# Two cross-attention layers on one core: output projection ahead of a value product, store waits behind the block barrier

## The chip, the cores and the metric

The kernel runs on one core of a Trainium2 chip. The metric is the device time of one execution in microseconds (us). The engines are the tensor engine (PE), the vector engine (DVE), the scalar engine (ACT), the general engine (POOL) and the sync engine (SP), which issues most of the transfers (DMA). Each runs its own list of instructions in order, and they meet only through semaphores.

## What is computed

Batch B = 8, S = 512 positions, C = 640 channels, H = 20 heads of D = 32, a context of 77 rows of 1024 channels, of which the last 4 are image rows. Two layers of cross-attention with a residual:

```python
# layer 0
x = x + attend(x @ Wq.T, ctx @ Wk.T, ctx @ Wv.T) @ Wo.T + bo     # softmax over 77 rows
# layer 1: text rows and image rows apart
q = heads(x @ W_q)
probs_t = softmax(q . heads(text @ W_k) * scale)                   # 73 text rows
text_out = probs_t . heads(text @ W_v)
qsem = l2norm(probs_t . text)                                      # per head
fused = q . heads(ip @ W_k) * scale + 0.5 * qsem . l2norm(ip)      # 4 image rows
ip_out = softmax(fused) * mask . heads(ip @ W_v)
x = x + (text_out + ip_out) @ W_out + b_out
```

(In layer 0 the reference's own image weights multiply an empty slice, as the context has 77 rows.)

## The kernel before

**Two blocks.** `context_block` computes keys, values, image terms and the Gram matrices of the context for both layers, and stores them in DRAM. `attention_block` then runs 17 "halves", one for each batch of each layer (n = 0 to 16), the last of which only finishes batch 15. Each block holds one program for each engine. At the end of a block every engine passes a drain and a barrier (shown on line 123, where the context block is entered), so no engine begins the attention block before the last one has arrived.

**Precision.** Each fp32 operand of a projection is split in a high and a low part; a product of two is three matmuls (hi·hi, hi·lo, lo·hi, `PASSES`). A "piece" `(c, [k])` is the product of the output's channel tile c (of 5) with the input's channel tile k (of 5): three matmuls of 128x512. `project` (line 1261) issues them.

**The end of the context block.** SP stores keys (`kst`), values (`vst`) and the Gram matrices (`gst`) as they become ready, each on a semaphore: `k_out`, `v_out`, `g_out`, and `w1_out` for two split weights. At the end of its program (lines 303 to 310) it waits until all have landed. The attention block reads them from DRAM, and some of its tiles lie in SBUF where the staging tiles were.

**The start of the attention block.** DVE clears `key_bd` (line 1015, five memsets, semaphore `keys_zeroed`); SP loads the keys behind that, four copies for each group of four heads (line 771), then values, Gram matrix, bias and mask. POOL makes constants. PE begins with the query projection of batch 0 (15 matmuls for a tile, from `x_hl` and `wq_hl`, which the context block has filled in SBUF); ACT and DVE split it to `q_hl`, and the first scores (line 1180) need it and the keys of the first group.

**Slots.** A half has ten slots. Five groups (g = 0 to 4, four heads each) pass through a software pipeline: scores (lag 1 slot), transposes of the probabilities (line 1203, lag 4), Gram products (line 1219), and the value product (`values_product`, line 1238, lag 8), so the value products of groups 1 to 4 of a batch stand in slots 0, 2, 4 and 6 of the next half. `evac_o` and `split_o_lo` (lines 1008, 1020) split the product's output to `o_hl`, counted by `o_lo`; the output projection takes it from there, one input tile k for each group.

**The image path of a group.** DVE `context_product` and `context_norm`, POOL `ip_logits` (a power, line 824), DVE `ip_front`, an exponential on ACT, DVE `ip_back`, whose last step is a transpose (line 1107), and then `place_ip`: four copies on SP (line 793) that put the image probabilities into rows 96 to 99 of `pT`. The value product waits for them (`ip_in`).

**The last half (n = 16).** It has no batch of its own. In place of query projections PE runs the output projection of batch 15 in five banks, in pieces, by two tables: `TAIL_FIRST[slot]` stands ahead of the slot's Gram products and `TAIL_LAST[slot]` behind them. The slot's value product stands ahead of both. In slot 6, behind the fifth group's value product, come the last pieces, k = 4 of all five c. DVE then adds bias and residual (line 1158), and SP stores the outputs. A piece waits only for the `o_lo` of its k, and the first of a bank for the bank.

Of the kernel before, what the change touches and what calls it, by code (L numbers as in the profile page):

```python
# [16 lines left out]


# [1 line left out]

# [32 lines left out]
SLOTS = 10  # L53

PASSES = ((0, 0), (0, 1), (1, 0))


def program(nc, xT, ctxT, mask, L0_WqT, L0_WkT, L0_WvT, L0_WoT, L0_bo, L1_Wq, L1_Wk, L1_Wv, L1_Wkip, L1_Wvip,
            L1_Wo, L1_bo, outT):
    x1T = nc.dram_tensor("x1T", (B, C, S), F32, kind="Internal").ap()  # L60
    keys = [nc.dram_tensor(f"keys{i}", (G, P, 2, B, L), F32, kind="Internal").ap() for i in range(2)]
    values = [nc.dram_tensor(f"values{i}", (TOK, C), F32, kind="Internal").ap() for i in range(2)]
    values_ip = nc.dram_tensor("values_ip", (B * N_IP, C), F32, kind="Internal").ap()
    gram = nc.dram_tensor("gram", (B, L, L), F32, kind="Internal").ap()

    split_weights = [nc.dram_tensor(f"split_weights{i}", (P, 2, KC, C), F32, kind="Internal").ap() for i in range(2)]
    with ExitStack() as ctx:
        sb = lambda name, shape, dt: ctx.enter_context(nc.sbuf_tensor(name, shape, dt))
        wq_hl = sb("wq_hl", [P, 2, KC, C], F32R)
        wo_hl = sb("wo_hl", [P, 2, KC, C], F32R)  # L70

        with ExitStack() as early:
            craw = early.enter_context(nc.sbuf_tensor("craw", [P, KE, TOK], F32))
        x_hl = sb("x_hl", [P, 2, KC, S], F32R)
        context_block(nc, ctxT, [L0_WkT, L0_WvT, L1_Wkip, L1_Wvip, L1_Wk, L1_Wv],
                      {"wq0": L0_WqT, "wo0": L0_WoT, "wq1": L1_Wq, "wo1": L1_Wo}, xT[0], keys, values, values_ip, gram,
                      split_weights, wq_hl, wo_hl, x_hl, craw)
        attention_block(nc, [xT, x1T, outT], split_weights, [L0_bo, L1_bo], keys, values, mask, values_ip, gram,
                        wq_hl, wo_hl, x_hl)


def context_block(nc, ctxT, weights, later_weights, x0, keys, values, values_ip, gram, split_weights, wq_hl, wo_hl, x_hl, craw):

# [5 lines left out]
    KM = (G + 1) // 2  # L91
    VC = C // 2
    BANKS = 6
    K_RING = 3

    k_chunks = lambda j: [(j, 0, KM * P), (j, KM * P, C - KM * P)]
    v_chunks = lambda j: [(j, 0, VC), (j, VC, VC)]
# [25 lines left out]
    with ExitStack() as ctx:  # L123
# [30 lines left out]
        sq_done = sem("sq_done")  # L154
        u_ps = sem("u_ps")
        k_hi, k_lo = sem("k_hi"), sem("k_lo")
        k_out = [sem(f"k_out{i}") for i in range(K_RING)]

        v_cp = [sem(f"v_cp{e}") for e in range(2)]
        v_out = [[sem(f"v_out{e}{i}") for i in range(2)] for e in range(2)]  # L160
        kip_cp = [sem(f"kip_cp{e}") for e in range(2)]
        kipT_ps, kipT_hi, kipT_lo = sem("kipT_ps"), sem("kipT_hi"), sem("kipT_lo")
        norm_ps, norm_mx, norm_r = sem("norm_ps"), sem("norm_mx"), sem("norm_r")
        g_ps, g_cp, g_sc, g_out = sem("g_ps"), sem("g_cp"), sem("g_sc"), sem("g_out")
        w1_out = [sem(f"w1_out{i}") for i in range(2)]

# [14 lines left out]
        index = {u: i for i, u in enumerate(units)}  # L183
        kunits = [u for u in units if u[0] in (K0, K1)]
        vunits = [u for u in units if u[0] in (V0, V1, VIP)]
        kindex = {u: i for i, u in enumerate(kunits)}
        vindex = {u: i for i, u in enumerate(vunits)}
        jobs_end = {chunk: index[units_of(chunk)[-1]] + 1 for chunk in chunks}
# [73 lines left out]
        @block.sync  # L262
        def _(sp):
            def store_k(u):
                i = kindex[u]
                j, m, h = u
                sp.wait_ge(k_lo, i + 1)
                sp.wait_ge(k_hi, i + 1)
                dst = keys[0 if j == K0 else 1][m, :, :, h * NB_H:(h + 1) * NB_H].rearrange("p e b l -> p e (b l)")
                sp.dma_start(dst, kst[i % K_RING][:].bitcast(F32)).then_inc(k_out[i % K_RING], 16)  # L270

            def store_v(u):
                e, i = vindex[u] % 2, vindex[u] // 2
                j, t, c0 = u
                n = rows_of(j, t)
                sp.wait_ge(v_cp[e], i + 1)
                dst = values_ip if j == VIP else values[0 if j == V0 else 1][t * P:t * P + n, :]
                sp.dma_start(dst[:, c0:c0 + VC], vst[e][i % 2][0:n, :]).then_inc(v_out[e][i % 2], 16)

            for k in range(KE):  # L280
                load(sp, 0, loads[0], k, k + 1).then_inc(first_in[k], 16)
                load_ctx(sp, k)
            for chunk in chunks:
                for u in chunk_units[chunk]:
                    if u in kindex:
                        store_k(u)
                    elif u in vindex:
                        store_v(u)
                if chunk == k0b:
                    sp.wait_ge(g_cp, B)  # L290
                    sp.wait_ge(g_sc, B)
                    sp.dma_start(gram.rearrange("b r l -> r b l"), gst[:]).then_inc(g_out, 16)
                ip_next = {k0b: kipa, v0a: kipb, v0b: vipa, k1a: vipb}
                if chunk in ip_next:
                    load_ip(sp, ip_next[chunk])
                for i, what in enumerate((WQ1, WO1)):
                    if what in beside.get(chunk, []):

                        sp.wait_ge(w_hi, all_split(what))
                        sp.wait_ge(w_lo, all_split(what))  # L300
                        sp.dma_start(split_weights[i], (wq_hl, wo_hl)[i][:].bitcast(F32)).then_inc(w1_out[i], 16)

            for r in range(K_RING):
                sp.wait_ge(k_out[r], 16 * len(range(r, len(kunits), K_RING)))
            for e in range(2):
                for r in range(2):
                    sp.wait_ge(v_out[e][r], 16 * len(range(2 * r + e, len(vunits), 4)))
            sp.wait_ge(g_out, 16)
            for i in range(2):
                sp.wait_ge(w1_out[i], 16)  # L310

        @block.scalar
        def _(act):
# [263 lines left out]
                        ip_partials(ip, mps[ip == vipb]).then_inc(ip_ps, 1)  # L577


def attention_block(nc, xs, split_weights, bias, keys, values, mask, values_ip, gram, wq_hl, wo_hl, x_hl):  # L580


    PV_LAG = (6, 8)
# [4 lines left out]
    with ExitStack() as ctx:  # L588
# [32 lines left out]
        e = sb("e", [P, G, E_ROW])  # L621
# [124 lines left out]
        def store_out(sp, m, par, c, layer, source=None):  # L746
# [9 lines left out]
        tail_outs = [e[:, c, 0:S] for c in range(KC)]  # L756

        TAIL_FIRST = {0: [(0, [0])], 1: [(0, [1]), (1, [0])], 2: [(1, [1]), (2, [0])], 3: [(2, [1]), (3, [0])]}
        TAIL_LAST = {4: [(3, [1]), (0, [2]), (1, [2]), (2, [2]), (3, [2]), (4, [0, 1, 2])],
                     5: [(0, [3]), (1, [3]), (2, [3]), (3, [3]), (4, [3])]}  # L760

        def load_w1(sp, i, c):
# [71 lines left out]

        block = ctx.enter_context(nc.Block())

        @block.sync
        def _(sp):

            for g in range(G):  # L840
                sp.wait_ge(keys_zeroed, g + 1)
                load_keys(sp, 0, g, 0)
# [65 lines left out]
        def _(pool):  # L908
            for zeros in (val, gm):
# [5 lines left out]
            nc.gpsimd.affine_select(out=ident[:], in_=ident[:], compare_op=ALU.not_equal, fill=1.0, base=0,  # L915
                                    pattern=[[-1, P]], channel_multiplier=1).then_inc(consts, 1)

            nc.gpsimd.memset(e[:, :, NT * GL:E_ROW], 0.0).then_inc(consts, 1)

            def half(n, par, cur, prev, nxt):  # L920
# [465 lines left out]
```

## Time and profile before

| | us |
|---|---|
| median of 3 runs | 1275.45 (1275.0 to 1275.99) |
| the profiled execution | 1271.33 |
| its span, first to last instruction | 1269.5 |
| PE busy | 1235.3 (97%) |
| DVE busy | 744.0 (59%) |
| ACT busy | 630.4 (50%) |
| POOL busy | 445.9 (35%) |
| mean granted clock of PE | 0.996 |

PE is the engine that sets the time. The granted clock is a share of 2.4 GHz: 1.00 is that, 0.50 is 1.2 GHz. Times within the execution count from its first instruction. The context block ends at about 165 us, the last half begins at about 1220 us.

### The profile page before, as it was taken

To read this page: it belongs to the slowest core of one execution; us is meant where nothing else is said; L and a number is where in the kernel's file an instruction comes from. 1 tells how busy PE (TensorE), PEld (TensorE's weight loads), DVE (VectorE), ACT (ScalarE), POOL (GpSimd) and SP (SyncE) were. 2 spreads that over 40 slices of the span, in tenths; PEclk is the share of its full clock that TensorE was granted. 3 is DMA by queue.
4 is the path that set the end of the run, shared out by engine and by line. 5 is a ranking of instruction groups with operands and counts; after the bars stand their busy time and mean duration, and the time that the engine had idled before them with its cause. 6 is when DMAs were issued, how large, how long until landed. Compare 5 with 4: busy or idle time off the path is not lost.

```text
span 1269.5 us, 23614 instructions
## 1 busy us (share of the span) xinstructions
PE 1235.3 (97%) x7742; PEld 1029.4 (81%) x7742; DVE 744.0 (59%) x1363; ACT 630.4 (50%) x2013; POOL 445.9 (35%) x391
## 2 busy tenths in 40 slices
PE   8999988999999999999999999999999999999997
PEld 8999976777778777877788888888888888888865
DVE  4324357666566666665456666666666666666654
ACT  4223426444444444444656656555565555656541
POOL 1200015233332423233334453444535444354341
PEclk9999999999999999999999999999999999999999
DMA  6788622232231313135324221312313122121121
GB/s 234 250 304 289 248 55 55 63 101 74 70 98 55 99 46 113 47 104 156 104 80 137 56 91 42 87 30 57 91 42 89 27 68 79 43 89 32 52 78 43
DMA packets 105354, 123.08 MB, mean 97 GB/s; under 512 B 43579, under 2 KB 69163, under 8 KB 104975
## 3 DMA queue, kind: packets, MB, share of 16 engines
q1 hardware_dynamic: 101551, 104.80, 27.1%
q0 software_dynamic: 3680, 16.78, 3.8%
q8 instruction: 61, 1.00, 0.3%
q14 instruction: 62, 0.51, 0.1%
HBM read 82.95 MB, written 37.26 MB: 95 GB/s over the span
## 4 chain that ended last, share of the span: by engine, by line
PE 75%; DVE 4%; ACT 3%; issue 2%; DMA 1%; POOL 1%; SPq 0%; DVEq 0%; ACTq 0%; POOLq 0%
PE a_proj_ps L1261 39%; PE a_t_ps L1203 10%; PE a_s_ps L1180 10%; PE a_o_ps L1238 6%; PE a_t_ps L1219 5%; PE a_g_ps L1219 4%; ACT a_e L994 2%; DMA x1T<-a_outs 1%; PE a_s_ps L1261 1%; DVE a_o_hl L1020 1%; DVE a_prod L1066 1%; POOL x_hl L808 0%; DVE a_e L1036 0%; POOL a_e L816 0%; DVE a_row_max L1034 0%
## 5 line engine op out<-in xcount | busy, mean ns | idle before, releaser
L816 POOL TENSOR_TENSOR a_e<-a_e,a_den 128x616 f32<-128x616 f32 (+1 forms) x160 | 191.2, 1195 | 586.1 <-DVE a_den L1054 586.1
L1261 PE MATMUL a_proj_ps<-x_hl,wq_hl 128*128 128x512 f32 x1200 | 305.1, 398 | 3.4 <-PEq L123 3.2
L1261 PE MATMUL a_proj_ps<-a_o_hl,wo_hl 128*128 128x512 f32 x1155 | 295.4, 400 | 5.6 <-DVE a_o_hl L1020 5.6
L1261 PEld LDWEIGHTS a_proj_ps<-x_hl,wq_hl 128*128 128x128 f32 x1200 | 216.7, 188 | 61.7 <-issue 16.9
L1261 PEld LDWEIGHTS a_proj_ps<-a_o_hl,wo_hl 128*128 128x128 f32 x1155 | 209.4, 189 | 62.7 <-issue 15.1
L967 ACT ACTIVATE a_pT<-a_t_ps 96x1024 f32<-96x1024 f32 x160 | 163.4, 1022 | 157.0 <-PE a_t_ps L1203 89.7
L994 ACT ACTIVATE a_e<-a_s_ps,a_row_max 128x73 f32<-128x73 f32 x640 | 194.2, 337 | 0.0
L1180 PE MATMUL a_s_ps<-a_key_bd,a_q_hl 128*128 128x308 f32 x960 | 174.6, 317 | 4.9 <-issue 2.5
L1203 PEld LDWEIGHTS a_t_ps<-a_ident,a_e 128*96 128x96 f32 x1280 | 142.4, 127 | 41.1 <-issue 30.2
L1203 PE MATMUL a_t_ps<-a_ident,a_e 128*96 128x128 f32 x1280 | 168.3, 275 | 2.1 <-ACT a_pT L967 2.1
L1180 PEld LDWEIGHTS a_s_ps<-a_key_bd,a_q_hl 128*128 128x128 f32 x960 | 139.1, 189 | 12.7 <-issue 7.2
L994 ACT ACTIVATION_READ_ACCUMULATOR a_e<-a_s_ps,a_row_max 128x1 f32 x640 | 142.9, 223 | 0.0
L824 POOL TENSOR_TENSOR a_rnorm<-a_norm,a_neg_half 128x16 f32<-128x16 f32 x40 | 116.4, 2911 | 58.6 <-DVE a_norm L1077 57.9
L1066 DVE TENSOR_TENSOR a_prod<-a_t_ps,a_e 128x308 f32<-128x308 f32 x80 | 38.3, 478 | 158.2 <-PE a_t_ps L1219 158.0
L976 ACT ACTIVATE a_e<-a_e 128x616 f32<-128x616 f32 x80 | 57.5, 719 | 131.5 <-DVE a_e L1036 131.5
L1034 DVE TENSOR_REDUCE a_row_max<-a_s_ps 128x8 f32<-128x616 f32 x80 | 63.8, 797 | 79.7 <-PE a_s_ps L1180 79.7
L808 POOL TENSOR_TENSOR x_hl<-a_xraw,x_hl 128x512 fp32r<-128x512 f32 x75 | 96.2, 1283 | 0.0
L1238 PE MATMUL a_o_ps<-a_pT,a_val 96*32 96x512 f32 (+1 forms) x640 | 86.3, 611 | 7.1 <-issue 3.6
L1219 PEld LDWEIGHTS a_t_ps<-a_gm,a_pT 96*128 96x128 f32 x640 | 83.7, 191 | 9.1 <-ACT a_pT L967 2.8
L1219 PEld LDWEIGHTS a_g_ps<-a_gm,a_pT 96*128 96x128 f32 x640 | 83.9, 192 | 6.7 <-DVE a_prod L1066 0.2
L1042 DVE TENSOR_REDUCE a_den<-a_e 128x8 f32<-128x616 f32 x80 | 63.6, 795 | 40.1 <-ACT a_e L976 40.1
L1219 PE MATMUL a_t_ps<-a_gm,a_pT 96*128 96x96 f32 x640 | 82.5, 272 | 1.8 <-ACT a_pT L967 1.8
(103 smaller groups left out, 1332.7 us busy)
## 6 DMA issues: line engine op xcount, KB each, us to landing
a_res<-xT SPq DMA_DIRECT2D x40, 256.0 KB, 3.0
x1T<-a_outs SPq DMA_DIRECT2D x40, 256.0 KB, 3.1
a_xraw<-x1T SPq DMA_DIRECT2D x40, 256.0 KB, 2.8
a_xraw<-xT SPq DMA_DIRECT2D x35, 256.0 KB, 2.8
a_res<-x1T SPq DMA_DIRECT2D x35, 256.0 KB, 3.2
outT<-a_outs SPq DMA_DIRECT2D x35, 256.0 KB, 3.0
keys<-kst SPq DMA_DIRECT2D x20, 308.0 KB, 3.4
a_key_bd<-keys SPq DMA_DIRECT2D x320, 19.2 KB, 2.1
```

The costliest lines, as they stand in the source:

```text
L808: nc.gpsimd.tensor_tensor(x_hl[:, 1, k, :], xraw[(par * KC + k) % 2][:], x_hl[:, 0, k, :].bitcast(F32), ALU.subtract).then_inc(x_lo, 1)
L816: nc.gpsimd.tensor_tensor(v, v, r.unsqueeze(3).to_broadcast([P, 2, HG, keys_of(layer)]), ALU.mult).then_inc(prob_done, 1)
L824: nc.gpsimd.tensor_tensor(rnorm[:], norm2[:], neg_half[:], ALU.pow).then_inc(rnorm_done, 1)
L967: nc.scalar.activation(buf[0:WIN, 2 * hp:2 * hp + 2, :], t_ps[0:WIN], ACT.Copy).then_inc(t_copied, 1)
L994: ex = nc.scalar.activation(e_v[g][:, 2 * tp + b, h, 0:L_TEXT], s_ps[:, b, h * L:h * L + L_TEXT], ACT.Exp, bias=row_max[:, k:k + 1], accum ...
L1034: nc.vector.tensor_reduce(mx, src, AX.X, ALU.max).then_inc(max_done, 1)
L1042: nc.vector.tensor_reduce(den[:, 0, :].rearrange("p (t h) -> p t h", h=HG), pair_view((m, mp, i, layer)), AX.X, ALU.add).then_inc(den_done, 1)
L1180: mm = nc.tensor.matmul(s_ps[:, b, 0:GL], q_hl[:, a, g, t * P:(t + 1) * P], key_bd[:, w, g, :], start=(a == w == 0), stop=(a == 1))
L1203: mm = nc.tensor.transpose(t_ps[0:WIN, hh, t * P:(t + 1) * P], e[:, g, at:at + WIN], ident[:])
L1219: mm = nc.tensor.matmul(g_bank[hh][:, t, :], buf[0:WIN, 2 * hp + hh, t * P:(t + 1) * P], gm[0:WIN, mp, :], start=(t == 0), stop=(t == NT - ...
L1238: mm = nc.tensor.matmul(o_ps[h * D:(h + 1) * D, :], val[0:rows, at:at + D], buf[0:rows, h, :], start=True, stop=True, tile_position=(0, h ...
L1261: mm = nc.tensor.matmul(bank, w[:, a, k, c * P:(c + 1) * P], rhs[:, b, k, :], start=(k == 0 and a == b == 0), stop=(k == k_of - 1 and a == 1))
```

## The change

**1. The waits.** The semaphores `k_out`, `v_out`, `g_out` and `w1_out` are made in `program` and handed to both blocks in a record, `ContextStores`. SP no longer waits for its stores at the end of the context block. Instead `wait_context_stores` stands at the start of SP's attention program, ahead of the first key load, and in POOL's, ahead of the memset of the padding of `e`.

**2. The tables.** Four pieces, (3, [1]), (0, [2]), (1, [2]) and (2, [2]), move from `TAIL_LAST[4]` to a new `TAIL_LAST[3]`, from behind the fourth group's value product (slot 4) to ahead of it.

```diff
@@ context_block, end of SP's program @@
-            for r in range(K_RING):
-                sp.wait_ge(k_out[r], 16 * len(range(r, len(kunits), K_RING)))
-            for e in range(2):
-                for r in range(2):
-                    sp.wait_ge(v_out[e][r], 16 * len(range(2 * r + e, len(vunits), 4)))
-            sp.wait_ge(g_out, 16)
-            for i in range(2):
-                sp.wait_ge(w1_out[i], 16)
@@ attention_block @@
-        TAIL_LAST = {4: [(3, [1]), (0, [2]), (1, [2]), (2, [2]), (3, [2]), (4, [0, 1, 2])],
+        TAIL_LAST = {3: [(3, [1]), (0, [2]), (1, [2]), (2, [2])], 4: [(3, [2]), (4, [0, 1, 2])],
                      5: [(0, [3]), (1, [3]), (2, [3]), (3, [3]), (4, [3])]}
...
+        def wait_context_stores(queue):
+            for r in range(K_RING):
+                queue.wait_ge(stores.k_out[r], 16 * len(range(r, stores.k_units, K_RING)))
+            for e in range(2):
+                for r in range(2):
+                    queue.wait_ge(stores.v_out[e][r], 16 * len(range(2 * r + e, stores.v_units, 4)))
+            queue.wait_ge(stores.g_out, 16)
+            for i in range(2):
+                queue.wait_ge(stores.w1_out[i], 16)
+
         @block.sync
         def _(sp):
 
+            wait_context_stores(sp)
             for g in range(G):
...
+            wait_context_stores(pool)
             nc.gpsimd.memset(e[:, :, NT * GL:E_ROW], 0.0).then_inc(consts, 1)
```

SP's list at the hand-over. First before; the first row is the last store, the branches are the end of one block and the start of the other:

```order
L278 DMA values<-vst 104x320 [waits v_cp1]
L123 UNCONDITIONAL_BRANCH [waits v_out10,v_out11,v_out01,g_out,v_out00,w1_out0,k_out2,w1_out1,k_out1,k_out0]
L837 UNCONDITIONAL_BRANCH [waits barrier_Pool_Activation_PE_DVE_SP_release]
L771 DMA a_key_bd<-keys 32x2x77 [waits a_keys_zeroed]
L771 DMA a_key_bd<-keys 32x2x77 x3
```

The same place on SP after:

```order
L293 DMA values<-vst 104x320 [waits v_cp1]
L139 UNCONDITIONAL_BRANCH
L853 UNCONDITIONAL_BRANCH [waits barrier_Pool_Activation_PE_DVE_SP_release]
L777 DMA a_key_bd<-keys 32x2x77 [waits v_out11,v_out10,g_out,v_out01,w1_out0,v_out00,w1_out1,k_out2,a_keys_zeroed,k_out1,k_out0]
L777 DMA a_key_bd<-keys 32x2x77 x3
```

The ten store waits have moved from ahead of the barrier to ahead of the first key load; on POOL the same ten stand ahead of its last memset.

PE's list in slots 4 to 6 of the last half, before, from the fourth group's value product on (`a_o_ps<-a_pT0`) to the fifth's (`a_pT1`). The banks of the tiles c = 0 to 4 are `proj_ps1`, `proj_ps0`, the two halves of `s_ps`, and `t_ps`:

```order
L1238 MATMUL a_o_ps<-a_pT0,a_val 32x512 x4
L1261 MATMUL a_s_ps<-a_o_hl1,wo_hl 128x512 x3
L1261 MATMUL a_proj_ps1<-a_o_hl1,wo_hl 128x512 x3
L1261 MATMUL a_proj_ps0<-a_o_hl1,wo_hl 128x512 x3
L1261 MATMUL a_s_ps<-a_o_hl1,wo_hl 128x512 x6
L1261 MATMUL a_t_ps<-a_o_hl1,wo_hl 128x512 x9
L1261 MATMUL a_proj_ps1<-a_o_hl1,wo_hl 128x512 x3
L1261 MATMUL a_proj_ps0<-a_o_hl1,wo_hl 128x512 x3
L1261 MATMUL a_s_ps<-a_o_hl1,wo_hl 128x512 x6
L1261 MATMUL a_t_ps<-a_o_hl1,wo_hl 128x512 x3
L1238 MATMUL a_o_ps<-a_pT1,a_val 32x512 x4
```

The same stretch of PE's list after, from the end of slot 3 on:

```order
L1279 MATMUL a_s_ps<-a_o_hl1,wo_hl 128x512 x3
L1279 MATMUL a_proj_ps1<-a_o_hl1,wo_hl 128x512 x3
L1279 MATMUL a_proj_ps0<-a_o_hl1,wo_hl 128x512 x3
L1279 MATMUL a_s_ps<-a_o_hl1,wo_hl 128x512 x3
L1256 MATMUL a_o_ps<-a_pT0,a_val 32x512 x4
L1279 MATMUL a_s_ps<-a_o_hl1,wo_hl 128x512 x3
L1279 MATMUL a_t_ps<-a_o_hl1,wo_hl 128x512 x9
L1279 MATMUL a_proj_ps1<-a_o_hl1,wo_hl 128x512 x3
L1279 MATMUL a_proj_ps0<-a_o_hl1,wo_hl 128x512 x3
L1279 MATMUL a_s_ps<-a_o_hl1,wo_hl 128x512 x6
L1279 MATMUL a_t_ps<-a_o_hl1,wo_hl 128x512 x3
L1256 MATMUL a_o_ps<-a_pT1,a_val 32x512 x4
```

The twelve matmuls of the first four rows now stand in front of the fourth group's value product; four pieces are left between it and the five pieces of k = 3. In the trace a value product's and a transpose's or Gram product's matmuls count double (x8 for four).

## Rows read from the trace of the kernel before

**Rows 1.** Page, its first line: the span of the profiled execution
```profile
span 1269.5 us, 23614 instructions
```

**Rows 2.** Timeline of the hand-over: start, us, engine, line, what, count [idle before, releaser]
```profile
154.83 10.44 PE L492 MATMUL ups<-whl,chl 128*128 128x320 f32 x70
...
162.26 3.91 SPq L278 DMA_DIRECT2D values<-vst  x2
...
168.50 4.36 PE L1261 MATMUL a_proj_ps<-x_hl,wq_hl 128*128 128x512 f32 x18 [3.23 <-PEq L123]
168.68 3.17 DVE L1015 MEMSET a_key_bd<- 128x616 f32 x5 [2.87 <-PEq L123]
...
169.28 5.19 SPq L771 DMA_DIRECT2D a_key_bd<-keys  x8
...
172.85 0.69 DVE L1138 TENSOR_TENSOR a_q_hl<-a_proj_ps,a_q_hl 128x512 fp32r<-128x512 f32 x1 [1.01 <-ACT a_q_hl L979]
...
173.62 1.09 PE L1180 MATMUL a_s_ps<-a_key_bd,a_q_hl 128*128 128x308 f32 x6 [0.75 <-DVE a_q_hl L1138]
```

**Rows 3.** Waits (total, times, longest) and lines 307, 123 (ns min/median/max, starts)
```profile
SPq L307 <- DMA values<-vst: 1.5, 1, 1.5
...
L307 SPq EVENT_SEMAPHORE  x2: 17/22/28, 167.7 to 167.8; - x2
...
L123 POOLq DRAIN  x1: 9856/9856/9856, 145.1 to 145.1; - x1
...
L123 SPq DRAIN  x1: 13/13/13, 168.2 to 168.2; - x1
```

**Rows 4.** Line 771, the key loads from 165 to 173: issue to landing
```profile
DMA to landing us min/median/max: 2.1/2.2/2.4
```

**Rows 5.** Chain that ended last, last 35 us: start, us, what
```profile
1235.30 1.94 PE a_o_ps L1238 x8
...
1245.53 2.83 issue
1248.36 1.29 PE a_o_ps L1238 x8
1249.64 1.58 PE a_s_ps L1261 x3
1251.22 2.02 PE a_proj_ps L1261 x6
1253.24 1.36 PE a_s_ps L1261 x6
...
1260.04 1.04 PE a_o_ps L1238 x8
```

**Rows 6.** Timeline of DVE: transposes of the fourth and fifth group
```profile
1243.27 0.71 DVE L1107 STREAM_TRANSPOSE a_pipT<-a_pip 128x512 f32<-128x512 f32 x1
...
1253.28 0.71 DVE L1107 STREAM_TRANSPOSE a_pipT<-a_pip 128x512 f32<-128x512 f32 x1
```

**Rows 7.** Timelines of DVE and POOL: third output split, fifth group's power
```profile
1240.87 0.68 DVE L1020 TENSOR_TENSOR a_o_hl<-a_o_ps,a_o_hl 128x512 fp32r<-128x512 f32 x1
...
1247.74 2.91 POOL L824 TENSOR_TENSOR a_rnorm<-a_norm,a_neg_half 128x16 f32<-128x16 f32 x1 [9.07 <-DVE a_norm L1077]
```

**Rows 8.** Windows: length, busy (count) of five engines, PEclk, DMA share, GB/s
```profile
168.50:172.20 3.70, 3.70 (x16) 3.07 (x17) 2.86 (x5) 0.00 (x0) 1.53 (x7) 1.00 0.09 16
1228.70:1230.10 1.40, 0.00 (x0) 0.00 (x0) 0.97 (x5) 1.16 (x2) 0.09 (x1) 1.00 0.00 0
1232.10:1238.80 6.70, 5.89 (x24) 3.47 (x24) 2.02 (x3) 1.72 (x3) 3.52 (x3) 0.50 0.05 7
1245.60:1248.30 2.70, 0.00 (x0) 0.00 (x0) 1.99 (x3) 0.26 (x1) 0.56 (x1) 1.00 0.09 10
1249.10:1252.40 3.30, 3.30 (x11) 2.25 (x8) 1.27 (x4) 0.85 (x2) 2.17 (x3) 0.50 0.00 0
...
1262.50:1266.20 3.70, 3.67 (x15) 2.72 (x15) 2.72 (x4) 0.00 (x0) 0.00 (x0) 1.00 0.29 109
```

More of the change, by code:

```diff
@@ L19 @@
 from contextlib import ExitStack
+from dataclasses import dataclass
 import concourse.bass as bass
@@ L55 @@
 PASSES = ((0, 0), (0, 1), (1, 0))
+K_RING = 3
+@dataclass
+class ContextStores:
+    k_out: list
+    v_out: list
+    g_out: object
+    w1_out: list
+    k_units: int = 0
+    v_units: int = 0
 def program(nc, xT, ctxT, mask, L0_WqT, L0_WkT, L0_WvT, L0_WoT, L0_bo, L1_Wq, L1_Wk, L1_Wv, L1_Wkip, L1_Wvip,
@@ L68, in program @@
         sb = lambda name, shape, dt: ctx.enter_context(nc.sbuf_tensor(name, shape, dt))
+        stores = ContextStores(
+            k_out=[ctx.enter_context(nc.semaphore(f"k_out{i}")) for i in range(K_RING)],
+            v_out=[[ctx.enter_context(nc.semaphore(f"v_out{e}{i}")) for i in range(2)] for e in range(2)],
+            g_out=ctx.enter_context(nc.semaphore("g_out")),
+            w1_out=[ctx.enter_context(nc.semaphore(f"w1_out{i}")) for i in range(2)])
         wq_hl = sb("wq_hl", [P, 2, KC, C], F32R)
@@ L76, in program, with context_block @@
                       {"wq0": L0_WqT, "wo0": L0_WoT, "wq1": L1_Wq, "wo1": L1_Wo}, xT[0], keys, values, values_ip, gram,
-                      split_weights, wq_hl, wo_hl, x_hl, craw)
+                      split_weights, wq_hl, wo_hl, x_hl, craw, stores)
         attention_block(nc, [xT, x1T, outT], split_weights, [L0_bo, L1_bo], keys, values, mask, values_ip, gram,
-                        wq_hl, wo_hl, x_hl)
-def context_block(nc, ctxT, weights, later_weights, x0, keys, values, values_ip, gram, split_weights, wq_hl, wo_hl, x_hl, craw):
+                        wq_hl, wo_hl, x_hl, stores)
+def context_block(nc, ctxT, weights, later_weights, x0, keys, values, values_ip, gram, split_weights, wq_hl, wo_hl, x_hl, craw, stores):
     K0, V0, KIP, VIP, K1, V1 = range(6)
@@ L93, in context_block @@
     BANKS = 6
-    K_RING = 3
     k_chunks = lambda j: [(j, 0, KM * P), (j, KM * P, C - KM * P)]
@@ L156, in context_block @@
         k_hi, k_lo = sem("k_hi"), sem("k_lo")
-        k_out = [sem(f"k_out{i}") for i in range(K_RING)]
+        k_out, v_out, g_out, w1_out = stores.k_out, stores.v_out, stores.g_out, stores.w1_out
         v_cp = [sem(f"v_cp{e}") for e in range(2)]
-        v_out = [[sem(f"v_out{e}{i}") for i in range(2)] for e in range(2)]
         kip_cp = [sem(f"kip_cp{e}") for e in range(2)]
@@ L163, in context_block @@
         norm_ps, norm_mx, norm_r = sem("norm_ps"), sem("norm_mx"), sem("norm_r")
-        g_ps, g_cp, g_sc, g_out = sem("g_ps"), sem("g_cp"), sem("g_sc"), sem("g_out")
-        w1_out = [sem(f"w1_out{i}") for i in range(2)]
+        g_ps, g_cp, g_sc = sem("g_ps"), sem("g_cp"), sem("g_sc")
         def units_of(chunk):
@@ L185, in context_block @@
         vunits = [u for u in units if u[0] in (V0, V1, VIP)]
+        stores.k_units, stores.v_units = len(kunits), len(vunits)
         kindex = {u: i for i, u in enumerate(kunits)}
@@ L577, in _, with attention_block @@
                         ip_partials(ip, mps[ip == vipb]).then_inc(ip_ps, 1)
-def attention_block(nc, xs, split_weights, bias, keys, values, mask, values_ip, gram, wq_hl, wo_hl, x_hl):
+def attention_block(nc, xs, split_weights, bias, keys, values, mask, values_ip, gram, wq_hl, wo_hl, x_hl, stores):
     PV_LAG = (6, 8)
```

## Prediction

> **What bounds the kernel now.** I read the page first: the span is 1269.5 us and TensorE (PE) is busy nearly all of it [rows 1]. So only the places where PE stands still, or runs at its lower clock, can give time. The change touches two such places, the hand-over from the context block to the attention block and the last half. I read the timeline at the one and the chain that ended last at the other, and then the granted clock at both.
>
> *The hand-over.* PE's last context matmul ends at 154.83 + 10.44 = 165.27 and its first attention matmul starts at 168.50: 3.23 us idle, ended by the barrier (line 123) [rows 2]. Who is late to the barrier? SP issues the last store of the values until 162.26 + 3.91 = 166.17, then waits 1.5 us for it to land (line 307, over at 167.7) and only then goes to the barrier [rows 2, 3]. From the end of that wait to PE's first matmul it takes 168.50 - 167.7 = 0.8.
>
> *The last half.* PE stands still for 2.83 us, from 1245.53 to 1248.36, in front of the value product of the fourth group [rows 5]. The profile names no releaser ("issue"). The program gives it: that product needs the image probabilities, which four small copies of SP (line 793) bring. The vector engine (DVE) finished their transpose at 1243.27 + 0.71 = 1243.98, so from transpose to product it is 4.38 us [rows 5, 6]. After the wait PE works without a stop until the fifth group's product, which starts at 1260.04 [rows 5].
>
> **Part one: the waits leave the context block.** Ten waits leave SP ahead of the barrier, and return on SP ahead of the first key load, and on POOL ahead of its last memset. Without them SP can go to the barrier at 166.17, and PE starts at 166.17 + 0.8 = 166.97 instead of 168.50: 1.5 us earlier. DVE (its five memsets of the keys) and POOL start earlier by the same.
>
> Behind the waits on SP are the key loads, and PE's first scores need four of them. SP passes the last store's wait at 167.7 as before, and then some 0.3 us of waits that are already fulfilled (the two checks at line 307 start at 167.7 and 167.8, and 0.2 is left for the others, an estimate); the first memset of the keys is over too (five take 3.17, so 168.68 + 0.63 - 1.5 = 167.8). The first key load thus leaves at 168.0 rather than 169.28, 1.3 us earlier. Eight issues take 5.19 us, 0.65 each; the fourth left at 171.23 and landed, at 2.1 to 2.4 us, between 173.3 and 173.6 [rows 2, 4]. The scores started at 173.62, right behind the last query split (172.85 + 0.69 = 173.54) [rows 2]. Both things they need come at the same time, one moves by 1.5 and the other by 1.3. I take **1.4**. On POOL only one small memset stands behind the waits ahead of the first normalisation, which isn't due before 177 (the first scores come at 173.62), so nobody waits for it. All later work on PE follows from what precedes it, and no timer or outside event holds it, so the 1.4 us stays until the end.
>
> **Part two: four pieces move ahead of the fourth group's value product.** A piece is three matmuls of 128x512. The chain has 1.36 us for six at the higher clock, so 0.68 for a piece; the last fifteen with the pipeline's end took 3.7 [rows 5, 8]. Four pieces are 2.7 us. They fit in the 2.83 us of waiting, and they need only the split output of the third group, which was there at 1240.87 + 0.68 = 1241.55 [rows 7]. The product stays at 1248.36; if it slipped, by 0.1 at most.
>
> What follows it is now 1.04 for the product (at the higher clock, as the fifth one ran), four pieces, and the five last pieces of the fourth group: 1248.36 + 1.04 + 2.7 + 3.4 = 1255.5. The fifth group's product could go then, but its own four copies aren't there. DVE's transpose for it ends at 1253.28 + 0.71 = 1253.99; plus 4.38 gives 1258.37 [rows 6]. That chain (DVE norm, 2.91 us of POOL from 1247.74, DVE, the four copies) starts on the Gram products of slot 3, ahead of the moved pieces, so it isn't delayed [rows 7]. The product thus starts at **1258.37 instead of 1260.04: 1.67 us gained**. The idle time isn't gone: 2.8 us of it moves from before the fourth product to before the fifth (1255.5 to 1258.37). The next thing that is late is the copies.
>
> **The clock, the term in dispute.** The granted clock decides what the moved idle time costs. In the last half it stood at 0.50 (1.2 GHz) twice: for 6.7 us from 1232.1 on, not long after 1.4 us without a matmul, and for 3.3 us from 1249.1 on, after 2.7 us without one and 0.6 of the product [rows 8]. In the second stretch three pieces took 1.58 + 2.02 = 3.60 us instead of 2.04, and the product 1.29 instead of 1.04: 1.8 us lost [rows 5]. Before the change this loss lay ahead of the fifth product; it is the reason why PE came to it after its copies. The last fifteen matmuls ran at 2.4 GHz, with 11.7 us of unbroken work before the last product and 1.4 us of idle time behind it [rows 5, 8].
>
> After the change, the last product (1.04) and the last fifteen matmuls (3.7) come behind an idle stretch like that from 1245.6 on, and then behind a second one of 1.44 us, in which ACT and DVE take the product out. I expect the clock to fall once there as it did, and to cost the same **1.8**. The tail then gives back its gain: -1.67 + 1.8 = +0.1. The bounds are 0 (the clock stays up) and, with everything behind the wait at 1.2 GHz, 3.7 more for the fifteen matmuls and 0.9 for the product (1.94 at 1235.30 against 1.04 [rows 5]): 4.6. I take 1.8 because the idle stretch of 2.7 us is the nearest row to the new one.
>
> The Trainium skill ("TensorE: Matmul & The Clock Gate", "HAM oscillation — how this bites in real kernels") says that a burst of matmuls behind a transfer wait starts at the lower clock each time, and that this costs half of the time spent there. It speaks against this change. By it the lower stretch of 3.3 to 6.7 us in these rows would cost 1.7 to 3.4 us and the tail would come out between level and 1.7 us worse.
>
> **Sum.** -1.4 (hand-over) + 0.1 (tail) = -1.3 against the profiled execution (1271.33, of which 1269.5 is the span). The median of the plain runs is 4.1 us higher, 1275.45; the profile doesn't show why, and I carry the difference over: 1275.45 - 1.3 = **1274.1**. In those runs, the 3.23 us at the hand-over may have brought the clock down too; here it didn't. If it did, up to 1.8 us more goes away with half of that wait. This widens the range downward.
>
> **Rivals.**
> *The clock stays up in the tail* (the moved idle time costs nothing): -1.4 - 1.67 = -3.1, so 1272.4. For it: after 3.23 us of idle at the hand-over the clock stayed at 1.00, and the first fifteen matmuls of the query projection took 3.70 us [rows 8]. Against: both the long gaps of the last half that came behind narrower work brought it down. Chance 0.27.
>
> *The hand-over gives nothing.* Each engine passes a drain at line 123 before the barrier. SP's took 13 ns, but with its store already landed; POOL's, started at 145.1, took 9856 ns behind a DMA of its own [rows 3]. If SP's drain holds until the store has landed, the wait of 1.5 us only changes its name and the change doesn't do what it says there: 1275.45 + 0.1 = 1275.5. Against: POOL's queue is another kind (software), and the drains of the compute engines ended with their work. Chance 0.13. The Trainium skill ("VectorE: DVE Perf Modes", "The DRAIN you can't avoid") speaks of such framing drains as some 12 ns on all five engines; by that this rival falls and the 1.4 stands, while POOL's row differs from it.
>
> *Slower than before.* The clock falls ahead of the fifth product and doesn't come back until the end, as from 1232.1 to 1238.8, where PE's work also had gaps in it. Price 4.6 against 1.67: +2.9 in the tail, +1.5 in sum, 1277.0; the point from which it decides is 3.1 us lost to the clock, that is some 6 of the last 7.4 us at 1.2 GHz. Chance 0.10, and only together with the drain (+2.9) would it be over 0.2% slower.
>
> **How the numbers follow.** Forecast (1273.3 to 1275.0 with its own bounds) 0.48, clock stays 0.27, no gain at the hand-over 0.13, slower 0.10, other 0.02. A measurement of this kernel tells about 0.2%, 2.55 us, from no change. Only the rival with the clock up reaches this (faster: 0.27 and a little from runs where the hand-over gives more, less what falls short, 0.28); slower by as much 0.04; the rest, 0.68, is within. The range takes the clock rival with 0.6 below it, and leaves out the upper part of the slow one: 1271.8 to 1276.2.
>
> **What the profile after would show.** Right: PE's idle at the barrier near 1.7 us, SP's 1.5 us of waiting for the store now ahead of the first key load, scores some 1.4 us earlier; no idle time ahead of the fourth product; some 2.8 us ahead of the fifth; and a granted clock of 0.50 in the last seven microseconds. Wrong: a drain on SP of over a microsecond; an idle time ahead of the fourth product; the last fifteen matmuls in 3.7 us (then the clock rival holds) or in over 6 (then the slow one).

## The result, and the profile after

| | before | after |
|---|---|---|
| median of 18 runs each, us | 1274.9 (1271.13 to 1277.2) | 1270.05 (1268.62 to 1275.1) |
| the profiled execution | 1271.33 | 1270.19 |
| its span | 1269.5 | 1268.4 |
| its mean granted clock | 0.996 | 0.997 |

The ratio is 0.9971, with a 95% interval of 0.996 to 0.9982: about 3.7 us faster (2.3 to 5.1). The means differ by 3.7 us too (1274.53 and 1270.86), the medians by 4.9, as the runs of each kernel lie in lumps. The forecast was 1.3 us. The median lies below the range that I gave (1271.8 to 1276.2).

The two profiled spans, however, differ by only 1.1 us. The 3.7 us are thus not in the pair of traces that one would compare first. I read that pair first all the same, since it shows what the edit does.

**The hand-over.** The timeline of the profile after, PE and SP from 160 to 178 us (start, us, engine line op, what, count, idle before and its releaser):

```profile
159.72 5.74 PE L498 MATMUL ups<-whl,chl 128*128 128x320 f32 x38
...
162.44 3.91 SPq L293 DMA_DIRECT2D values<-vst  x2
...
166.88 4.36 PE L1279 MATMUL a_proj_ps<-x_hl,wq_hl 128*128 128x512 f32 x18 [1.42 <-PEq L139]
...
168.22 10.29 SPq L777 DMA_DIRECT2D a_key_bd<-keys  x16
...
171.23 0.69 DVE L1156 TENSOR_TENSOR a_q_hl<-a_proj_ps,a_q_hl 128x512 fp32r<-128x512 f32 x1 [1.01 <-ACT a_q_hl L997]
...
172.56 1.08 PE L1198 MATMUL a_s_ps<-a_key_bd,a_q_hl 128*128 128x308 f32 x6 [1.32 <-DMA a_key_bd<-keys]
```

PE's idle time at the barrier is 1.42 us where it was 3.23 [rows 2]. The first scores start 7.10 us behind the end of the last context matmul (172.56 - 165.46); before it was 8.35 (173.62 - 165.27): 1.25 us gained. The scores wait for the keys now, no longer for the query split: the split ended at 171.92, and the keys landed 0.6 later. SP's wait for the last store is still there, but behind the barrier, where only the key loads stand behind it. From the waits of SP in the profile after (total, times, longest), to [rows 3]:

```profile
SPq L848 <- DMA values<-vst: 1.1, 1, 1.1
```

And line 139 of it, the barrier (duration in ns, first and last start):

```profile
L139 POOLq DRAIN  x1: 10011/10011/10011, 144.9 to 144.9; - x1
...
L139 PEldq DRAIN  x1: 2828/2828/2828, 162.7 to 162.7; - x1
...
L139 SPq DRAIN  x1: 208/208/208, 166.4 to 166.4; - x1
```

SP's drain took 0.2 us with its store still on the way (the wait behind it ran until 166.8 + 1.1 = 167.9). It doesn't hold until the data has landed.

**The last half.** The chain that ended last, in the profile after (start, us, what), to [rows 5]:

```profile
1245.28 1.39 PE a_proj_ps L1279 x6
1246.67 0.68 PE a_s_ps L1279 x3
1247.35 0.03 issue
1247.38 1.07 PE a_o_ps L1256 x8
...
1254.12 0.68 PE a_t_ps L1279 x3
1254.80 2.57 issue
1257.37 1.10 PE a_o_ps L1256 x8
...
1259.12 0.70 DVE a_o_hl L1038
1259.82 0.04 issue
1259.86 2.93 PE a_proj_ps L1279 x6
1262.79 1.60 PE a_s_ps L1279 x6
1264.39 0.69 PE a_t_ps L1279 x3
```

The fourth group's product (1247.38) follows its predecessor without a wait. The wait stands in front of the fifth (1257.37) and is 2.57 us long. The last fifteen matmuls take 2.93 + 1.60 + 0.69 = 5.2 us where they took 3.7, and windows of the profile after say why (length, busy and count of the five engines, PEclk, DMA share, GB/s), to [rows 8]:

```profile
1255.00:1257.00 2.00, 0.00 (x0) 0.00 (x0) 0.00 (x0) 0.00 (x0) 0.00 (x0) 1.00 0.11 12
1257.00:1258.00 1.00, 0.64 (x8) 0.19 (x8) 0.00 (x0) 0.00 (x0) 0.00 (x0) 1.00 0.00 0
...
1260.00:1261.00 1.00, 1.00 (x3) 0.81 (x4) 0.00 (x0) 0.00 (x0) 0.00 (x0) 0.50 0.00 0
1261.00:1262.00 1.00, 1.00 (x4) 0.81 (x3) 0.45 (x1) 0.00 (x0) 0.00 (x0) 0.50 0.00 0
1262.00:1263.00 1.00, 1.00 (x3) 0.73 (x3) 0.47 (x2) 0.00 (x0) 0.00 (x0) 0.50 0.00 0
```

From 1259.86 to 1263 PE runs at 1.2 GHz.

**The ledger of the pair.** I cut both spans at four marks: the last context matmul, the first scores, the last Gram product of slot 3 (1244.40 before, 1243.43 after), and the fifth value product.

| stretch | before | after | difference |
|---|---|---|---|
| to the end of the last context matmul | 165.27 | 165.46 | +0.19 |
| to the first scores | 8.35 | 7.10 | -1.25 |
| to the last Gram product of slot 3 | 1070.78 | 1070.87 | +0.09 |
| to the fifth value product | 15.64 | 13.94 | -1.70 |
| to the end | 9.46 | 11.03 | +1.57 |
| span | 1269.5 | 1268.4 | -1.10 |

So in this pair the forecast's sum is what happened. What has to be explained is why the plain runs are 2.6 us farther apart (3.7) than the profiled spans (1.1).

### The profile page after: what moved, and what is told of

Its sections match the earlier page's. It is cut to its first block, busy times and chain, and to the rows that moved or that the text cites. A ratio compares the mean times of both kernels' runs of the same rounds, so it can differ in the third digit from the quotient of the medians.

```text
span 1268.4 us, 23618 instructions
## 1 busy us (share of the span) xinstructions
PE 1234.4 (97%) x7742; PEld 1029.5 (81%) x7742; DVE 744.2 (59%) x1363; ACT 630.8 (50%) x2013; POOL 445.9 (35%) x391
## 4 chain that ended last, share of the span: by engine, by line
PE 88%; DVE 4%; ACT 3%; issue 2%; DMA 1%; POOL 1%; SPq 1%; DVEq 0%; ACTq 0%; POOLq 0%
PE a_proj_ps L1279 39%; PE a_t_ps L1221 10%; PE a_s_ps L1198 10%; PE a_o_ps L1256 6%; PE ups L498 6%; PE ups L495 6%; PE a_t_ps L1237 5%; PE a_g_ps L1237 4%; ACT a_e L1012 2%; PE mps L572 1%; PE a_s_ps L1279 1%; DVE a_o_hl L1038 1%; DVE a_prod L1084 1%; DMA x1T<-a_outs 0%; DVE a_e L1054 0%
```

## The experiments

**A number that helps.** The mean granted clock of an execution bounds what its slow stretches cost: at half speed for t us, at most half of t is lost, and the mean falls by 0.5 t / 1270, so the loss is at most (1 - clock) x 1270 us. It is less where slow work only fills time in which PE would have waited. The plain runs of the kernel before (75 of them beside the experiments) fall in three lots by this clock:

| kernel before, mean clock | runs | median us |
|---|---|---|
| 0.996 or more | 23 | 1271.0 |
| 0.994 to 0.995 | 14 | 1273.2 |
| 0.993 or less | 38 | 1275.2 |

From the first lot to the last the mean clock falls by 0.003 or more, which is 0.003 x 1270 = 3.8 us or more, and the medians differ by 4.2: the spread of this kernel goes with its clock. The number doesn't say in which place the clock was down, and two executions can differ from the rule by a microsecond or two (e9 and e10 below: 0.992 and 0.995, with times 0.3 us apart). The profiled execution (0.996, 1271.33) belongs to the first lot, 23 of 75. The changed kernel had 12 of 18 runs at 0.997.

My theory was that in most executions the 3.23 us of idle time at the hand-over brings the clock down, and that the waits' move takes this away too. The rivals: that the tail gives the gain, or that the gain is that of work which starts earlier, with the clock no part of it.

**e1_waits_only** takes the pieces back to where they were and leaves the waits moved; **e2_tables_only** does the opposite, in the kernel before.

```diff
# e1, from the changed kernel (e2: the reverse, in the kernel before)
-        TAIL_LAST = {3: [(3, [1]), (0, [2]), (1, [2]), (2, [2])], 4: [(3, [2]), (4, [0, 1, 2])],
+        TAIL_LAST = {4: [(3, [1]), (0, [2]), (1, [2]), (2, [2]), (3, [2]), (4, [0, 1, 2])],
```

> Only the first half of the change: the store waits stand in the attention programs, the tail tables are those of before. Theory 1 (the hand-over's 3.23 us of idle time brings the clock down in most plain runs of the kernel before, though not in the profiled one, and the shorter idle time of 1.4 us doesn't): this kernel holds nearly all of the gain, 3 to 4.5 us on the median, and the mean granted clock of its runs is higher than before's. Theory 2 (the gain beyond the 1.1 us of the two profiled spans comes from the tail tables): 1.0 to 1.5 us only. By my prediction's own terms: 1.3.

> Only the second half of the change: four pieces ahead of the fourth group's value product, the waits where they were. Theory 1: within 0.7 us of before on the median (1.7 us gained up to the fifth product, 1.5 to 2 lost to the clock behind it). Theory 2: 2.5 to 3.5 us faster. In the profile, idle time of about 2.6 us ahead of the fifth product and a granted clock of 0.50 for some 3.4 us behind it.

e1: 1270.45 (12 runs) against 1273.92 (35), ratio 0.9972 (0.9956 to 0.9987): 3.5 us, nearly all of the gain. e2: 1271.94 (12), ratio 0.9986 (0.9973 to 0.9999), 2.0 us faster in the median and 1.3 in the mean, but anything from 0.1 to 3.4 by the interval; that lies between the two expectations (within 0.7, and 2.5 to 3.5). Taken the other way, the changed kernel and e1 differ by 0.4 in mean (1270.86 and 1270.48), with the wrong sign, and an interval of 1.7 either way. The waits carry the gain; the pieces' share isn't settled by these two. One thing speaks against the pieces: five of e1's twelve runs had a mean clock of 0.999 (1267.3 to 1269.4 us), and none of the changed kernel's 18 was above 0.997. What e2's profile shows of the hand-over is the first direct sight of the cause. Its timeline of PE:

```profile
169.14 5.73 PE L1261 MATMUL a_proj_ps<-x_hl,wq_hl 128*128 128x512 f32 x18 [3.22 <-PEq L123]
175.60 1.11 PE L1180 MATMUL a_s_ps<-a_key_bd,a_q_hl 128*128 128x308 f32 x6 [0.73 <-DVE a_q_hl L1138]
```

The same idle time as before the change, but 5.73 us for eighteen matmuls that took 4.36 [rows 2].

**e3_before_hand_fill** is the kernel before with twelve unused matmuls at the end of PE's context program. They stand in the idle time and read what lies in SBUF. Nothing starts earlier.

```diff
+            for i in range(12):
+                nc.tensor.matmul(mps[i % 2][:], chl[:, 0, 0, 0:P], chl[:, 0, 1, 0:512], start=True, stop=True)
```

> The kernel before, with twelve matmuls of 128x512 (results unused) at the end of PE's context program, so that PE is busy for 2.6 us of its 3.2 us of waiting at the hand-over; the barrier isn't any earlier. Theory 1: the clock stays up, so 2 to 3 us faster than before on the median, with no instruction of the real work earlier at the hand-over, and its runs lie together near the fastest ones of before (1271.3). Theory 2: same as before within 0.5 us.

1271.83 (12 runs), ratio 0.9984 (0.9972 to 0.9997): 2.1 us faster with more work. All twelve runs had a clock of 0.995 to 0.997, where the kernel before, in its 35 runs beside them, spreads from 0.989 to 0.997. The timeline of PE in e3:

```profile
164.49 2.97 PE L580 MATMUL mps<-chl 128*128 128x512 f32 x12
...
167.87 4.34 PE L1264 MATMUL a_proj_ps<-x_hl,wq_hl 128*128 128x512 f32 x18 [0.41 <-PEq L123]
...
172.95 1.11 PE L1183 MATMUL a_s_ps<-a_key_bd,a_q_hl 128*128 128x308 f32 x6 [0.73 <-DVE a_q_hl L1141]
```

SP still issues its last store until 161.63 + 3.91 = 165.54 and waits for it, and PE's first query matmul comes 2.3 us behind that, as before. Only the idle time is filled, and the eighteen take 4.34. The rival that only earlier work can gain falls. The two parts also add up: 2.1 us from filling the idle time and 1.25 from the shorter way make 3.35, and e1, which has both, is 3.4 below the kernel before in mean.

**e9_before_again, e10_before_again2 and e11_after_again** are the two kernels once more, unedited, each for a profile.

> The kernel before once more, unchanged, for a second profile of its hand-over. Theory 1: the clock falls to 0.50 at or shortly before PE's restart, the first eighteen matmuls take 5.7 to 7.2 us instead of 4.36, and the execution takes 1273.5 or more. If it holds there, as in the first profile: 4.36 us and about 1271.

> The same as the one before, a third profile of the kernel before. Its time should go with what the clock does at the hand-over: 4.36 us for the first eighteen matmuls near 1271, more of it near 1274 to 1276.

> The changed kernel once more, for a second profile. Theory 1: at the hand-over 1.4 us of idle time and 4.36 us for the first eighteen matmuls, as in its first profile; any time above 1270 is lost at 0.50 elsewhere, in the last half or at a turn between two halves.

1275.73, 1275.39 and 1270.89. The timeline of PE in e10, the kernel before itself:

```profile
168.84 7.01 PE L1261 MATMUL a_proj_ps<-x_hl,wq_hl 128*128 128x512 f32 x18 [3.22 <-PEq L123]
...
176.58 1.11 PE L1180 MATMUL a_s_ps<-a_key_bd,a_q_hl 128*128 128x308 f32 x6 [0.72 <-DVE a_q_hl L1138]
```

and windows of e10:

```profile
163.00:166.00 3.00, 2.62 (x18) 2.34 (x16) 0.34 (x1) 0.00 (x0) 0.00 (x0) 1.00 0.15 55
166.00:169.00 3.00, 0.16 (x1) 0.19 (x2) 0.15 (x1) 0.00 (x0) 0.20 (x1) 0.79 0.16 44
169.00:172.00 3.00, 3.00 (x8) 2.32 (x9) 2.67 (x5) 0.00 (x0) 1.38 (x7) 0.50 0.07 15
172.00:175.00 3.00, 3.00 (x9) 2.34 (x8) 0.19 (x1) 0.00 (x0) 0.00 (x0) 0.57 0.18 29
```

The clock falls while PE stands idle at the barrier, and the query projection runs at 0.50 for almost all of its 7 us. In the profiled execution before, the same stretch stood at 1.00 [rows 8].

The hand-over isn't all of the difference, however. The spans of e9 and e10 are 4.4 and 4.1 us longer than that of the profile before (1273.9 and 1273.6 against 1269.5), and the way from the last context matmul to the first scores has 1.3 and 2.6 of this (table below). e9 loses 2.1 more in the last half, where the clock was down for longer: 1.2 between the value product of slot 2 and the last Gram product of slot 3 (10.3 us; 9.1 before), 1.0 behind that. e10 loses 2.7 between the first scores and the last half, where the clock fell near 994 us, at a turn between two halves, and gets 1.6 back from slot 2 to the last Gram product (7.5 us), as the clock didn't fall there. So the clock makes the spread in several places, and the hand-over is the one that the waits' move touches. The timeline of PE in the last half, the value product of slot 2 and the last Gram product of slot 3, first e9:

```profile
1237.56 1.94 PE L1238 MATMUL a_o_ps<-a_pT,a_val 100*32 100x512 f32 x8 [0.26 <-issue]
...
1247.84 1.13 PE L1219 MATMUL a_g_ps<-a_gm,a_pT 96*128 96x96 f32 x8
```

and e10:

```profile
1240.99 1.07 PE L1238 MATMUL a_o_ps<-a_pT,a_val 100*32 100x512 f32 x8 [1.98 <-issue]
...
1248.47 1.13 PE L1219 MATMUL a_g_ps<-a_gm,a_pT 96*128 96x96 f32 x8
```

**e12_after_pe_waits** puts the ten waits on PE as well, in the changed kernel: the other engines begin as in the changed kernel, and PE waits for the stores too.

```diff
+            wait_context_stores(pe)
             schedule(pe, half)
```

> The changed kernel, but PE's attention program waits for the context stores as well. PE's idle time at the hand-over is then about 2.4 us (between the changed kernel's 1.4 and 3.2 of before), and its start some 0.6 us earlier than before. If only the start counts: 0.9 us slower than the changed kernel, and no more. If the idle time's length decides about the clock: the fall comes back in a part of the runs, and it is 1.5 to 2.5 us slower on the mean than the changed kernel.

1273.67 (12 runs), ratio 1.0005 (0.9991 to 1.0019): the gain is gone. In mean it is 0.8 us above the kernel before beside it (1273.22) and 3.2 above the changed kernel (1274.05 and 1270.86). PE stood idle longer than I expected, 3.01 us and not 2.4. The timeline of PE in e12:

```profile
168.46 7.14 PE L1279 MATMUL a_proj_ps<-x_hl,wq_hl 128*128 128x512 f32 x18 [3.01 <-DMA values<-vst]
...
176.31 1.11 PE L1198 MATMUL a_s_ps<-a_key_bd,a_q_hl 128*128 128x308 f32 x6 [0.72 <-DVE a_q_hl L1156]
```

PE starts 1.6 us later than in the profile after (168.46 and 166.88), and the keys' wait hides 0.6 of that, so 1.0 is left as delay. With the 2.8 that the eighteen matmuls lose (7.14 and 4.36) that makes the 3.8 by which the first scores are later in these two profiles (10.87 and 7.10), against 3.2 in the means of the runs.

**The hand-over in all profiles.** Three numbers from the timeline of each (us):

| profile | PE idle at the hand-over | first 18 matmuls | last context matmul to first scores |
|---|---|---|---|
| before | 3.23 | 4.36 | 8.35 |
| e2 | 3.22 | 5.73 | 9.68 |
| e5 | 3.23 | 7.21 | 11.14 |
| e9 | 3.23 | 5.69 | 9.65 |
| e10 | 3.22 | 7.01 | 10.96 |
| e12 | 3.01 | 7.14 | 10.87 |
| after | 1.42 | 4.36 | 7.10 |
| e1 | 1.42 | 4.32 | 6.96 |
| e4 | 1.42 | 4.36 | 7.06 |
| e11 | 1.42 | 4.33 | 7.03 |
| e3, filled | 0.41 | 4.34 | 8.30 |
| e6, filled | 0.30 | 4.34 | 6.93 |

With 3.0 us or more of idle time the clock fell in 5 of 6 profiles and cost 1.3 or 2.6 to 2.8 us (by the third column); with 1.42 or less it fell in none (e7 and e8, at 0.30, neither). The mean of the five with the waits in their old place is 9.96, that of the four with the waits moved 7.04: 2.9 us, of which 1.25 is the shorter way and the rest the clock. The Trainium skill ("TensorE: Matmul & The Clock Gate", "Why this matters for your kernels") warns that a long idle gap between bursts of matmuls brings the lower clock back. The hand-over's rows agree with it, with 3.0 us and more against 1.42 and less. No length between these two was tried there, and the length alone doesn't decide: in the last half the clock also fell behind 2.57 us of idle time (profile after, with the value product and 1.43 us more behind it), and not long after 1.4 us [rows 8].

**The tail.** **e4_after_tail_fill** fills the last two idle stretches of the changed kernel with unused matmuls, twelve ahead of the fifth product and six behind it. **e5_before_tail_fill4** fills the one ahead of the fourth product in the kernel before.

```diff
# e4
+                        if not has_cur and slot == G + 1:
+                            filler(n, par, 12)
                         values_product(*pu)
...
+                            filler(n, par, 6)
                             pe.wait_ge(o_lo, G * n)
# e5
+                        if not has_cur and slot == 4:
+                            pe.wait_ge(t_copied, 10 * n)
+                            filler(n, par, t_ps[:, 1], 12)
                         values_product(*pu)
```

> The changed kernel with unused matmuls in its two idle times of the tail: twelve ahead of the fifth group's value product and six behind it (2.7 and 1.4 us). If the clock's fall there costs what the profile after shows (fifteen matmuls in 5.2 instead of 3.7 us): 1.5 us faster than the changed kernel on the median, with a granted clock of 1.00 to the end; up to 4 us in the changed kernel's slowest runs, if these are the ones in which it stays down. If the idle time sets the time alone and the clock doesn't matter: no change, or slightly slower (0.2).

> The kernel before with twelve unused matmuls (2.7 us) where the change puts its four pieces, ahead of the fourth group's value product; the pieces stay behind it. It takes the idle time away but moves no work. Theory A (in the tail the clock is what the change wins and loses): the clock stays up between the fourth and the fifth product, the fifth starts 1.6 us earlier than in the kernel before (as its copies allow), the last fifteen matmuls stay at 2.4 GHz: 1.5 us faster than before on the median, and 1 us or more faster than the tables alone (e2). Theory B (the moved work itself is the gain): no faster than before.

e4: 1269.51 (12 runs), ratio 0.9962 (0.9947 to 0.9977), in mean 1.6 us below the changed kernel, just clear of the noise between two such lots (1.5 either way). Its chain at the end:

```profile
1255.44 0.68 PE a_t_ps L1283 x3
1256.12 2.72 PE a_t_ps L1278 x12
1258.84 1.00 PE a_o_ps L1256 x8
1259.84 1.59 PE a_t_ps L1278 x6
1261.43 1.51 PE a_proj_ps L1283 x6
1262.94 1.37 PE a_s_ps L1283 x6
1264.31 0.69 PE a_t_ps L1283 x3
```

The last fifteen take 3.6 us instead of 5.2. The fillers delay the fifth product by 0.1 and the pieces behind it by 0.1. e5: 1271.94 (12), ratio 0.9983 (0.9972 to 0.9995), 1.6 below the kernel before in mean, as expected; against e2 it is 0.7 in mean and nothing in the median, where I had expected 1 us or more.

The two, set beside each other from the last Gram product of slot 3 to the end of the span, show what the order itself is worth when the clock stays up in this stretch: 23.51 us in e5, with the old order, and 23.51 in e4, with the new one, so nothing. Unfilled, the old order took 25.10, 26.12, 25.16, 26.06 and 25.13 us in five profiles (before, e1, e3, e9, e10; mean 25.5), the new one 24.97, 24.97, 24.88, 25.98 and 24.78 (after, e2, e6, e11, e12; mean 25.1). That is 0.4 us for the pieces' move on average, less than the profiles of one order differ among themselves, and what it gives or takes comes from the clock.

**e6_after_hand_fill** adds six of e3's matmuls to the changed kernel. **e7_after_all_fill** fills the tail's idle stretches as well, in slots 1, 2 and 6, and **e8_after_all_fill_warm** adds nine small matmuls at the start of the program, before the first weights have come.

```diff
# e7, beside e6 and e4's (8 in slot 2 in the same place, 6 in slot 1:)
+                            if slot == 1:
+                                pe.wait_ge(exp_done, 10 * n)
+                                filler(n, par, s_ps[:, 1], 6)
# e8, besides
+            pe.wait_ge(consts, 1)
+            for i in range(9):
+                nc.tensor.matmul(mps[1][:, 0:P], ones[:], ones[:], start=True, stop=True)
```

> The changed kernel with six unused matmuls (1.4 us) at the end of PE's context program, so that it has no idle time at the barrier. If the changed kernel's shorter idle time at the hand-over (1.4 us) no longer brings the clock down: same as the changed kernel within 0.5 us. If it still does in the slower runs (1273.6 to 1275.1): these go away, 1 us faster on the mean.

> The changed kernel with unused matmuls in all idle times of PE that the theory blames: six at the hand-over, and in the last half six and eight ahead of slot 1's Gram product and slot 2's value product, twelve ahead of the fifth product and six behind it. Clock theory: no fall in the tail at all, so 1.5 us from the last fifteen matmuls and 1 to 1.6 us from the stretch after slot 2's product: 2.5 to 3 us faster than the changed kernel, 1267 to 1268, and 5.5 to 6.5 faster than before. If only waits set the time: equal to the changed kernel.

> The same as the one before, and nine unused matmuls of 128x128 at the program's start, while PE waits 5.9 us for its first operands. The first matmuls of the changed kernel take 0.25 us each (6 to 10 us from the start) where later ones take 0.13: the clock is down at the start too. If that is on the path: another 1 to 2 us. If the loads set the pace of the first chunk: nothing.

e6: 1270.63 (12 runs), the same as the changed kernel within the noise (0.5 us below it in mean, 1.2 either way). In none of the four profiles with 1.42 us of idle time did the clock fall there. Whether it does in the changed kernel's slowest runs stays open: four of its 18 lie at 1273.6 to 1275.1 with clocks of 0.993 and 0.994, and e6's slowest of 12 is at 1272.83. e7: 1267.70 (6 runs), ratio 0.9959 (0.9943 to 0.9974), 2.9 us below e6 in the median and 2.3 in the mean. e8: 1266.22 (6 runs), ratio 0.9944 (0.9928 to 0.9959), mean clock 0.999 to 1.000, and the fastest of all: 7.1 us below the kernel before beside it (1273.33), 4.4 below e6, which is the changed kernel in all but six matmuls. What the start gave in e8 can be seen from windows of it:

```profile
3.00:6.00 3.00, 2.23 (x13) 2.04 (x13) 1.36 (x2) 1.24 (x3) 0.00 (x0) 1.00 0.91 275
6.00:9.80 3.80, 3.14 (x23) 2.89 (x22) 2.14 (x4) 2.72 (x5) 0.00 (x0) 1.00 1.00 357
```

and from the same windows of the profile after:

```profile
3.00:6.00 3.00, 0.10 (x1) 0.10 (x1) 1.36 (x2) 1.46 (x3) 0.00 (x0) 1.00 0.97 312
6.00:9.80 3.80, 3.80 (x15) 3.80 (x16) 2.63 (x5) 2.93 (x6) 0.00 (x0) 1.00 1.02 373
```

From 6.0 to 9.8 us the changed kernel gets through 15 matmuls, 0.25 us each, without a break; e8 gets through 23 in 3.14 us, 0.14 each, and then waits for data. Its last context matmul ends at 164.03 us; in the thirteen other profiles that is between 164.6 and 165.9.

## Why the prediction was wrong

**The step that failed** is in the sum: "the median of the plain runs is 4.1 us higher, 1275.45; the profile doesn't show why, and I carry the difference over". That difference was not a constant beside the change. It was mostly the clock, and a part of it the clock at the hand-over, the very place that the change touches: in four of the five profiles with the waits in their old place (e2, e5, e9, e10) a part or nearly all of the query projection ran at 0.50, and in the profiled execution of before it didn't. In the two further profiles of the kernel before, the hand-over has 1.3 of 4.4 us and 2.6 of 4.1; the rest was lost in the last half and at a turn between halves. The term that was mis-sized is thus "-1.4 (hand-over)". It measured -1.25 in the pair of profiles, but -2.9 between the means of five and of four of them, and e1, which has this term alone, was 3.5 us faster in its runs. I had it in a side sentence ("may have brought the clock down too"), with up to 1.8 us and no chance of its own; e10 and e5 lost 2.6 and 2.8. It needed a rival of its own, at 1275.45 - 1.3 less a fall of the clock of 1.3 to 2.8 us, that is 1271.4 to 1272.9, and the 4.1 us between the profiled execution and the median pointed to it.

That rival would still have been above the 1270.05 that came. A second, smaller part of the miss is the number that I started from: 1275.45 is the median of three runs, and that of 18 is 1274.9 (of the 35, 23 and 17 beside the experiments 1273.92, 1273.33 and 1273.47). For the rest, the medians of kernels whose runs lie in lumps move more than their means.

**The barrier.** Start of PE 166.88 (forecast 166.97), idle 1.42 (1.7), first key load 168.22 (168.0), scores 1.25 us earlier (1.4). The two things that the scores need came nearly together, as expected; the keys are the later by 0.6.

**The rival of the drain** fell: 208 ns on SP with the store on the way. The Trainium skill ("VectorE: DVE Perf Modes", "The DRAIN you can't avoid") has the drains of a kernel's preamble and postamble at some 12 ns on all five engines. These, between two blocks, agree with that only in SP's 13 ns of before: after the change they are 208 ns on SP, 528 on DVE, 2828 on PE and 10011 on POOL.

**The moved pieces.** No wait ahead of the fourth product, 2.57 us ahead of the fifth (2.8), which comes 1.70 us earlier in the ledger (1.67). That held.

**The clock in the tail.** The loss was 1.5 us at the last fifteen matmuls (1.8), a net of -0.1 in the pair (+0.1). Over five profiles of each order it is -0.4, which is within their scatter. In e11 all fifteen ran slowly and took 2.93 + 2.56 + 0.79 = 6.3 us, 2.6 more than 3.7, so the loss isn't the same each time. In the five unfilled profiles of the new order the wait was 2.55 to 2.62 us and the fifteen took 5.1 to 6.3 us, so the rival in which the clock stays up happened in none of them; e4 shows it made by hand. The slower rival came near in e11, which meets its sign ("in over 6"), but 2.6 us is less than the 3.1 from which it decides, and the fifth product had run at the higher clock. In the runs it fell: the changed kernel is faster.

**The chances.** I gave 0.28 to faster by over 0.2%; the ratio is 0.29% faster with an interval that reaches 0.18%. The missing rival is a good part of what kept it so low.

**Open.** What the tables alone are worth in plain runs isn't settled: e2 is 1.3 us below the kernel before in mean, the changed kernel 0.4 above e1. Why the clock also fell at a turn between two halves, far from the change, in six of the fourteen profiles (near 833 us in e4, 837 in e5, 666 in e7, 987 in e8, 994 in e10, 989 in e11) wasn't tried. What the waits would cost on another queue than SP, POOL and PE wasn't tried either.

## What to carry to other kernels

When the profiled execution is faster than the median, ask what the others have that it lacks, before a forecast is carried over: one minus the mean granted clock, times the span, is the most that slow clock can have cost each run, and a second profile shows where. An idle stretch of PE costs its length and, at half speed behind it, up to nearly as much again (3.23 and 2.8 us here), so such stretches are worth shortening, or filling where no work can move. A wait for a transfer belongs behind a barrier, on the queue that needs it, and not ahead of it where all engines pay for it; e12 shows that the same waits on PE take the whole gain back.

## What the runs showed of the hardware that I had not expected

- The same idle time had three outcomes in the same place: no loss, 1.3 us, or 2.6 to 2.8 us. One profile doesn't tell the typical one.
- Unused matmuls make the kernel faster: -2.1 us by twelve of them at the hand-over (e3), -2.9 us by those of the tail (e7 against e6; -2.3 in mean), and -1.5 us more by nine small ones at the start (e8; -1.8 in mean).
- At the start of the program the granted clock stands at 1.00 in the rows while matmuls take 0.25 us each, almost twice what they take after the warm-up. There the record doesn't tell the speed, and the duration of a matmul does: the trace's first entry for the clock begins at 10.4 us in the profile after and at 4.3 us in e8, and ahead of it the rows show 1.00 without an entry.
